# Four graph layers in one kernel: groups of 2, 15 x 4 and 2 graphs, and a first stage of group 1 on tiles of its own

### Which function is being tuned?

```python
def _softmax(x, axis=-1):
    return jax.nn.softmax(x, axis=axis)
def _layernorm(x, axis=-1, eps=1e-05):
    m = jnp.mean(x, axis=axis, keepdims=True)
    v = jnp.var(x, axis=axis, keepdims=True)
    return (x - m) / jnp.sqrt(v + eps)
# x (64, 128, 256), adj (128, 128), all float32
def _L0_gnn_ref(x, adj, weight, bias):
    y = jnp.einsum('nm,bmd->bnd', adj, x)
    return jnp.einsum('bnd,do->bno', y, weight) + bias
def _L1_gnn_ref(x, W, a, beta, mask):
    h = jnp.einsum('bnc,cf->bnf', x, W)
    s1 = jnp.einsum('bnf,f->bn', h, a[:256, 0])
    s2 = jnp.einsum('bnf,f->bn', h, a[256:, 0])
    e = jax.nn.leaky_relu(s1[:, :, None] + s2[:, None, :], negative_slope=0.2)
    att = jax.nn.softmax(e * mask[None, :, :], axis=2)
    return jax.nn.elu(jnp.einsum('bij,bjf->bif', att, h) + beta * h)
def _L2_gnn_ref(x, w_qkv, w_proj, b_proj, ln_gamma, ln_beta, attn_mask):   # 8 heads of 32
    ...  # q, k, v = x @ w_qkv; masked softmax(q k^T * scale) v
    o = o @ w_proj + b_proj
    ...  # ln = layernorm(o) * ln_gamma + ln_beta
    return o + ln
def _L3_gnn_ref(x, in_mat, out_mat, w3_w, w3_b, u3_w, u3_b, w4_w, w4_b, w5_w, w5_b, u5_w, u5_b):
    h = x
    for _ in range(3):
        a_in = jnp.einsum('nm,bmd->bnd', in_mat, h)
        a_out = jnp.einsum('nm,bmd->bnd', out_mat, h)
        av = jnp.concatenate([a_in, a_out], axis=-1)
        z = jax.nn.sigmoid(_lin(av, w3_w, w3_b) + _lin(h, u3_w, u3_b))
        r = jax.nn.sigmoid(_lin(av, w4_w, w4_b) + _lin(h, u3_w, u3_b))
        hv = jnp.tanh(_lin(av, w5_w, w5_b) + _lin(r * h, u5_w, u5_b))
        h = (1.0 - z) * h + z * hv
    return h
x = _layernorm(x + _L0_gnn_ref(x, adj, ...))
x = _layernorm(x + _L1_gnn_ref(x, ..., adj))
x = _layernorm(x + _L2_gnn_ref(x, ..., adj))
x = _layernorm(x + _L3_gnn_ref(x, adj, adj, ...))
```

### Which lines change?

The first and the last group hold two graphs, the 15 between them four, so there are 17 groups. Every part works on the graphs that its group has. The first stage of group 1 runs in the gate stage's PSUM banks (GP) and on tiles that the gate stage or the store use later (ht, hv, a_hi and a_lo, res, x3_kept), with its own small tiles and load; the counts of semaphores follow from that. x3 of group 0 is turned into GQ instead of MP. The order of each engine now has three parts: a head, with every entry naming its group after @ and the weight preparation as entries of its own, a body that is the former list, played for iterations 2 to 11, and a tail, again with named groups. Two raw weights are loaded to ht0 instead of PT1.

```diff
 G = 4
-NG = B // G
+SIZES = (2,) + 15 * (4,) + (2,)
...
+    c_y.0@0 c_y.1@0 c_y.0@1 c_y.1@1 c_out0.0@0 c_out0.0@1 c_out0.1@1 c_x1t.0@0 c_x1t.1@0 c_x1t.0@1 c_x1t.1@1 c_h.0@0
+    c_h.1@0 c_h.0@1 c_s2@0 c_h.1@1 c_h.2@1 c_h.3@1 c_s2@1 c_et@0 c_hp.0@0 c_et@1 c_y.0@2 c_hp.0@1 c_hp.1@1 m_x2t.0@0
+    m_x2t.1@0 m_k.0@0 m_k.1@0 m_v.0@0 m_q.0@0 m_q.1@0 m_score.0@0 m_score.1@0 c_y.1@2 m_turn.0@0 m_turn.1@0
+    m_mix.0@0 m_turn.2@0 m_turn.3@0 m_mix.1@0 c_out0.0@2 m_proj.0@0 m_x2t.0@1 m_x2t.1@1 c_out0.1@2 m_k.0@1 m_k.1@1
...
 VECTOR_ORDER = """
+    c_ylo.0@0 c_ylo.1@0 c_ylo.0@1 c_ylo.1@1 c_x1sum.0@0 c_stats.0@0 c_x1sum.0@1 c_stats.0@1 c_x1sum.1@1 c_stats.1@1
+    layer1_weights c_x1lo.0@0 c_x1lo.1@0 c_x1lo.0@1 c_x1lo.1@1 att_weights c_scores@0 c_scores@1 c_erd@0 gate_sums
+    c_erd@1 c_eluin.0@0 c_eluout.0@0 c_stats.2@0 c_eluin.0@1 c_eluin.1@1 m_x2lo.0@0 m_x2lo.1@0 m_klo.0@0 m_klo.1@0
...
-SYNC_ORDER = "c_load+3 m_spread+2 g_store+0"
-AHEAD = 4
+SYNC_ORDER = """
+    c_load@1 c_load@2 c_load@0 m_spread@0 c_load@3 m_spread@1 m_spread@2 c_load@4 g_store@0 m_spread@3 g_store@1
+    |
+    c_load+3 m_spread+2 g_store+0
+    |
+    c_load@15 m_spread@14 g_store@12 c_load@16 m_spread@15 g_store@13 m_spread@16 g_store@14 g_store@15 g_store@16
+"""
+BODY = range(2, 12)
...
+        class FirstStage:
+            def __init__(self, name, ps, xin, x1, chi, clo, hs, mn):
+                self.ps, self.xin, self.x1, self.chi, self.clo, self.hs, self.mn = ps, xin, x1, chi, clo, hs, mn
+                self.e = mn[:, 0:2, :].rearrange("p a (b n) -> p (a b) n", b=2)
+                self.et = mn[:, 2:4, :].rearrange("p a (b n) -> p (a b) n", b=2)
+                self.s12 = sb(name + "_s12", [128, G, 2])
+                self.emax, self.enm, self.eden, self.erd = (sb(f"{name}_{n}", [128, G]) for n in ("emax", "enm", "eden", "erd"))
+                self.ln = ln_tiles(name + "_ln")
+        ASIDE = 1
+        c_own = FirstStage("c", CP, xin, x1, chi, clo, hs, mn)
+        c_aside = FirstStage("ca", GP, as_nodes(ht), as_nodes(hv), ahi, alo, res, x3_kept)
+        def first_stage(g):
+            return c_aside if g == ASIDE else c_own
...
+        def pairs(g):
+            return first(g) // 2
...
+        def through(g):
+            return 0 if g == ASIDE else ASIDE if g == ASIDE + 1 else g
...
+        def turned(g):
+            return GQ if g == 0 else MP
...
-        def run(order, parts, iterate, prepare={}):
-            table = []
-            for entry in order.split():
-                what, ahead = entry.split("+")
+        def run(order, parts, setup={}):
+            head, body, tail = (entries.split() for entries in order.split("|"))
+            def play(what, g):
                 name, _, k = what.partition(".")
-                table.append((parts[name], (int(k),) if k else (), int(ahead), prepare.get(what)))
-            most = AHEAD
-            def iteration(g):
-                for part, k, ahead, ready in table:
-                    if not isinstance(g, int) or 0 <= g + ahead < NG:
-                        part(g + ahead, *k)
-                    if isinstance(g, int) and g + ahead == 0 and ready:
-                        ready()
-            for g in range(-most, 1):
-                iteration(g)
-            for g in range(1, NG):
-                iteration(g)
+                parts[name](g, *((int(k),) if k else ()))
+            def play_all(entries):
+                for entry in entries:
+                    what, _, g = entry.partition("@")
+                    if g:
+                        play(what, int(g))
+                    else:
+                        setup[what]()
+            play_all(head)
+            for g in BODY:
+                for entry in body:
+                    what, ahead = entry.split("+")
+                    play(what, g + int(ahead))
+            play_all(tail)
...
-        raw_3 = [raw(PT[1], 0), raw(PT[1], 1)]
+        raw_3 = [raw(ht0, 0), raw(ht0, 1)]
...
-                if later(g):
-                    sp.wait_ge(y_mm, KB * g)
-                    sp.wait_ge(xb_done, g)
-                    sp.dma_start(xin[:, :, :], x[bass.ds(g * G, G)].rearrange("g n d -> n g d")).then_inc(x_loaded, 16)
+                if g == ASIDE:
+                    sp.dma_start(c_aside.xin[:, all_of(g), :], x[first(g):first(g + 1)].rearrange("g n d -> n g d")).then_inc(aside_loaded, 16)
+                elif later(g):
+                    sp.wait_ge(y_mm, KB * through(g))
+                    sp.wait_ge(xb_done, through(g))
+                    sp.dma_start(xin[:, all_of(g), :], x[first(g):first(g + 1)].rearrange("g n d -> n g d")).then_inc(x_loaded, 16)
 
...
             def c_rstd_part(g, n):
-                if n >= 2 or later(g):
-                    pool.wait_ge(c_done, 4 * g + n - 1)
-                rstd(4 * g + n, two(n % 2), c_ln, c_stats, c_ve, c_pow, c_nm, c_rstd)
+                i, tiles = n % 2, first_stage(g).ln
+                if n < 2:
+                    if c_pair_before(g, i):
+                        pool.wait_ge(c2_done, c_pair_before(g, i))
+                    rstd(pairs(g) + i, two(i), tiles, c1_stats, c1_ve, c1_pow, c1_nm, c1_rstd)
+                else:
+                    pool.wait_ge(c1_done, pairs(g) + i + 1)
+                    rstd(pairs(g) + i, two(i), tiles, c2_stats, c2_ve, c2_pow, c2_nm, c2_rstd)
...
             def y(g, k_):
+                c = first_stage(g)
                 if not later(g) and k_ == 0:
                     pe.wait_ge(ld_adjt, 16)
-                pe.wait_ge(x_loaded, 16 * (g + 1))
-                if later(g):
-                    pe.wait_ge(el_sum, 2 * g)
-                times_adj(CP, xin, k_).then_inc(y_mm, 1)
+                if g == ASIDE:
+                    pe.wait_ge(aside_loaded, 16)
+                else:
+                    pe.wait_ge(x_loaded, 16 * max(g, 1))
+                if through(g):
+                    pe.wait_ge(el_sum, pairs(through(g)))
+                times_adj(g, c.ps, c.xin, k_).then_inc(y_mm, 1)
 
             def out0(g, i):
+                c = first_stage(g)
...
             def x2t(g, k_):
-                pe.wait_ge(c_done, 4 * g + 4)
-                if later(g):
+                pe.wait_ge(c2_done, pairs(g + 1))
+                if g == 1:
+                    pe.wait_ge(o_biased, pairs(g))
+                elif later(g):
                     pe.wait_ge(ht0_set, g)
                     pe.wait_ge(h0_hi, g)
-                turn_nodes(MP, x2, k_).then_inc(x2t_mm, 1)
+                turn_nodes(g, MP, x2, k_).then_inc(x2t_mm, 1)
...
             def x3t(g):
-                pe.wait_ge(m_done, 2 * g + 2)
+                pe.wait_ge(m_done, pairs(g + 1))
                 for k_ in range(KB):
-                    last = turn_nodes(MP, x3, k_)
+                    last = turn_nodes(g, turned(g), x3, k_)
                 last.then_inc(x3t_mm, 1)
...
             def a_lo_part(g, n):
                 k_ = n % KB
                 dve.wait_ge(a_hi, step(g, n) + 1)
-                dve.tensor_tensor(alo[:, k_, :, :], feat(GP)[:, k_, :, :], ahi[:, k_, :, :], ALU.subtract).then_inc(a_lo, 1)
+                dve.tensor_tensor(alo[:, k_, all_of(g), :], feat(GP)[:, k_, all_of(g), :], ahi[:, k_, all_of(g), :], ALU.subtract).then_inc(a_lo, 1)
...
-            def features(ps, o, w, hi, lo, start=True, stop=True, again=False):
+            def features(g, ps, o, w, hi, lo, start=True, stop=True, again=False):
                 cols = slice(o * 128, o * 128 + 128)
                 for k_ in range(KB):
-                    last = three(pe, ps[:, o, :], (w[0][:, k_, cols], w[1][:, k_, cols]),
-                                 (flat(hi, k_), flat(lo, k_)), start and k_ == 0, stop and k_ == KB - 1, again)
+                    last = three(pe, ps[:, o, 0:SIZES[g] * N], (w[0][:, k_, cols], w[1][:, k_, cols]),
+                                 (flat(g, hi, k_), flat(g, lo, k_)), start and k_ == 0, stop and k_ == KB - 1, again)
                 return last
```

More of the change, by code:

```diff
@@ L227, in later, with first, all_of, count @@
         def later(g):
-            return not (isinstance(g, int) and g == 0)
+            return g > 0
+        def first(g):
+            return sum(SIZES[:g])
+        def all_of(g):
+            return slice(0, SIZES[g])
+        def pairs(g):
+            return first(g) // 2
+        def count(g):
+            return SIZES[g] // 2
+        def through(g):
+            return 0 if g == ASIDE else ASIDE if g == ASIDE + 1 else g
+        def c_pair_before(g, i):
+            for e in range(through(g) - 1, -1, -1):
+                if e != ASIDE and i < count(e):
+                    return pairs(e) + i + 1
+            return 0
+        def pair_before(g, i):
+            for e in range(g - 1, -1, -1):
+                if i < count(e):
+                    return pairs(e) + i + 1
+            return 0
+        def norm(g, n):
+            return 2 * pairs(g) + n // 2 * count(g) + n % 2
+        def norm_before(g, n):
```

(121 more changed lines are left out.)

499 lines of the change are left out of this document (356 added, 143 removed).

### What did one profiled run look like?

How to read it: one execution, slowest core, us unless ns; L and a number is a source line. 1 busy time by engine, 2 the same in 40 slices (tenths; PEclk the granted TensorE clock), 3 DMA queues, 4 the chain that set the end, 5 groups by cost and what they waited for, 6 DMA issues and landing times.

```text
span 1466.8 us, 27588 instructions
## 1 busy us (share of the span) xinstructions
PE 1389.7 (95%) x9152; PEld 1169.4 (80%) x9152; DVE 1129.1 (77%) x3633; ACT 981.6 (67%) x2620; POOL 574.5 (39%) x843
## 2 busy tenths in 40 slices
PE   4667999999999999999999999999999999999986
PEld 4556888888888888888888888888888888877874
DVE  4555887878788787878878787887878788786654
ACT  3363867767595766758586775858677585866643
POOL 2235243533434353443435244344524433452400
PEclk8779999999999999999999999999999999999998
DMA  5101002020110202010020201002020200101000
GB/s 154 41 4 38 7 1 59 1 59 1 30 30 1 59 2 58 1 30 30 1 59 1 59 1 39 21 2 58 1 59 1 49 11 5 40 1 44 1 15 15
DMA packets 32077, 39.92 MB, mean 27 GB/s; under 512 B 2752, under 2 KB 23744, under 8 KB 31936
## 3 DMA queue, kind: packets, MB, share of 16 engines
q1 hardware_dynamic: 31936, 38.16, 10.4%
HBM read 12.98 MB, written 8.39 MB: 15 GB/s over the span
## 4 chain that ended last, share of the span: by engine, by line
PE 92%; DVE 3%; ACT 2%; issue 1%; POOL 1%; DMA 0%; SPq 0%; ACTq 0%; POOLq 0%; DVEq 0%
PE GQ L253 10%; PE GQ L255 9%; PE GQ L254 9%; PE GP L253 6%; PE GP L255 6%; PE GP L254 6%; PE GP L932 6%; PE MP L253 4%; PE MP L255 4%; PE MP L254 4%; PE MP L1021 4%; PE MP L1035 4%; PE GQ L1107 3%; PE CP L253 2%; PE MP L1043 2%; PE CP L254 2%
## 5 line engine op out<-in xcount | busy, mean ns | idle before, releaser
L428 POOL TENSOR_TENSOR p<-p,prd 128x512 f32<-128x512 f32 x128 | 144.0, 1125 | 286.2 <-DVE prd L796 286.2
L533 ACT ACTIVATE p<-p,pnm 128x128 f32<-128x128 f32 x512 | 199.0, 398 | 13.7 <-DVE pnm L790 13.7
L253 PE MATMUL GQ<-a_lo,w_hi 128*128 128x512 f32 x384 | 159.6, 416 | 0.0
L255 PE MATMUL GQ<-a_hi,w_hi 128*128 128x512 f32 x384 | 152.1, 396 | 0.0
L254 PE MATMUL GQ<-a_hi,w_lo 128*128 128x512 f32 x384 | 151.3, 394 | 0.0
L593 ACT ACTIVATE hv<-GP,bias_v 128x512 f32<-128x512 f32 x96 | 65.9, 686 | 90.7 <-PE GP L255 90.7
L786 DVE CUSTOM_DVE_ANT_0 p<-MP,mask 128x128 f32<-128x128 f32 x512 | 118.4, 287 | 4.8 <-issue 4.7
L863 DVE SCALAR_TENSOR_TENSOR hv<-zt,hv 128x512 f32<-128x512 f32 x96 | 95.3, 993 | 22.9 <-ACT zt L588 19.0
L377 POOL TENSOR_TENSOR gln_ve<-gln_mv,eps 128x4 f32<-128x4 f32 x16 | 3.2, 202 | 275.9 <-DVE gln_mv L697 275.9
L578 ACT ACTIVATE rt<-GQ,bias_r 128x512 f32<-128x512 f32 x96 | 65.5, 682 | 66.9 <-PE GQ L255 66.9
L533 ACT ACTIVATION_READ_ACCUMULATOR p<-p,pnm 128x1 f32 x512 | 100.9, 197 | 0.0
(11 more groups left out here) (194 smaller groups left out, 4606.9 us busy)
## 6 DMA issues: line engine op xcount, KB each, us to landing
kd_both<-k_both SPq DMA_DIRECT2D x64, 256.0 KB, 4.3
xin<-in_x SPq DMA_DIRECT2D x16, 512.0 KB, 4.7
out<-res SPq DMA_DIRECT2D x16, 512.0 KB, 3.2
p<-in_w SPq DMA_DIRECT2D x2, 256.0 KB, 4.8
p<-in_wqkv SPq DMA_DIRECT2D x2, 256.0 KB, 6.1
pt<-in_w SPq DMA_DIRECT2D x2, 256.0 KB, 3.4
hn<-in_w SPq DMA_DIRECT2D x2, 256.0 KB, 4.2
rt<-in_w SPq DMA_DIRECT2D x2, 256.0 KB, 4.7
```

Source lines behind the costliest of these rows:

```text
L253: pe.matmul(dst, lhs[0], rhs[1], start=start, stop=False, skip_group_check=again)
L255: return pe.matmul(dst, lhs[0], rhs[0], start=False, stop=stop, skip_group_check=again)
L428: pool.tensor_tensor(p, p, prd[b % 2][:, block_heads(k_)].unsqueeze(2).to_broadcast((128, HB, N)), ALU.mult).then_inc(sc_norm, 1)
L533: last = act.activation(p[:, h_, :], p[:, h_, :], ACT.Exp, bias=pnm[b % 2][:, h_:h_ + 1], scale=SCALE, accum_out=pden[b % 2][:, h_:h_ + 1])
```

### How fast was the old version?

| | before |
|---|---|
| median of 3 runs | 1467.8 us (1467.74 to 1471.15) |
| the profiled execution's own time | 1468.72 us |
| its span | 1466.8 us |
| busy: PE, PEld | 1389.7 us (95%), 1169.4 us (80%) |
| busy: DVE, ACT, POOL | 1129.1, 981.6, 574.5 us |
| PE matmuls | 9152 |
| mean granted clock of TensorE | 0.978 |

### What was expected?

TensorE was taken to bound the kernel from 180 us on, leaving idle at both ends to win: -10 - 12 - 5 - 1.5 + 1 + 2 = -25.5, from 1467.8 to 1442 us, range 1426 to 1457.

### What happened to the run time?

Slower: a run takes 0.65% more time than it did.

| | before | changed |
|---|---|---|
| median | 1470.1 us (5 runs, 1467.74 to 1471.15) | 1479.46 us (5 runs, 1476.69 to 1481.65) |
| ratio | | 1.0065, 95% interval 1.0055 to 1.0076 |
| span of the profiled execution | 1466.8 us | 1474.9 us |
| PE busy | 1389.7 us | 1392.9 us |

A forecast was written before the change was run, and what follows sets the result against it.

The forecast's parts named there:

- What bounds the middle: From 180 us on, TensorE was said to bound the kernel and never idle.
- 22 us less idle: Head: TensorE was to lose 10 us of idle in the first stretch and 12 in the second.
- 5 for the clock: First two stretches: of about 16 us of slow TensorE clock, 5 were to be given back.
- 10 us less in the first 57.9 us: Start of the kernel: TensorE's 28.6 us of idle were to shrink by 10; input and weight loads stay.
- 12 less in the next 73.3 us: Second stretch of the head: TensorE's 26.5 us of idle were to shrink by 12.
- group 1's first stage would run in gaps of group 0: Head: group 1's first stage, on its own banks and tiles, was to run in the gaps of group 0's chain.
- took the gate weights off this chain: Head: gate weights were to leave group 0's serial chain, where a reciprocal behind weight preparation on VectorE cost a 17.7 us wait.
- halve the chain: Head: two graphs in group 0 were to halve each tile of its serial chain.
- 1.5 less for the closing: End of the kernel: closing normalisation and store, with 10.3 us of TensorE idle, were to lose 1.5 with two graphs.
- 1 more for the gate steps: Last gate stage: half the matmul work to hide the same handoffs was to add 1 us.
- The strongest way to slower: Halved matmuls take a full issue slot, some 0.23 us each: 48 us instead of 2, giving 1488 us; slower had chance 0.07.
- The 2 us allowed for them: Small groups: 204 matmuls of a group become twice as many narrow ones, adding 2 us.

### Why was the prediction wrong?

The main cause of the measured 9.4 us is the last group of two graphs. From the moment at which 50 graphs are stored, the last 14 take 262.5 us instead of 254.3, 8.2 us more. The loss stays when the tail is played by the body's list (262.7 us) and when only the sizes are changed (1479.69 us in all, 262.7 for the last 14 graphs). With the last group left out the kernel is 48.4 to 49.1 us faster, where two graphs at the steady rate are 42.5: 5.8 to 6.6 us go with that group. The other 1.6 of the 8.2 stay without it (213.4 us for the last 12 of 62 graphs, 211.8 in the kernel before). Nothing makes up for the loss, because the head comes out even: 50 graphs are stored at 1212.4 us instead of 1212.5.

**What bounds the middle.** That TensorE is never idle in the middle held: about 85.06 us between stores in both kernels.

**The head: 22 us less idle and 5 for the clock were forecast, and 0.1 us came.** The step that failed is the 22 us of idle, 24 of the 35 us between forecast and result: over the first 400 us TensorE idles 57.9 us instead of 55.7. In parts: the forecast had 10 us less in the first 57.9 us, and there it idles 30.5 us instead of 28.6. It had 12 less in the next 73.3 us, and these came, 15.0 instead of 26.5. But from 131 to 361 us it idles 12.4 us instead of 0.7, and for this the sum had no term at all: it took for granted that nothing is lost behind the two first stretches. The clock gave about what was forecast: busy time times the share of the clock not granted is 11.1 us in these two stretches (0.85 and 0.88) instead of 15.6 (0.77 and 0.81), 4.5 of the 5. The 0.1 us are what is left of 2.2 us more idle and 2.3 us less busy time (1154.5 us up to 50 graphs instead of 1156.8).

The first stretch: the forecast assumed that group 1's first stage would run in gaps of group 0. An engine works its list in order, and TensorE's list has group 1's products ahead of group 0's next one, while their data are loaded behind all weights. TensorE waited 16.2 us for them, and group 0's product with w0 started at 25.9 instead of 12.6 us; its attention normaliser on GpSimd ran at 47.6 instead of 38.7. With that load issued early the kernel took 1473.64 us, and with one copy on ScalarE also moved ahead of four weight copies 1470.36. So two places in the orders cost 9.1 us by the medians, 8.3 against the kernel before as timed beside each. The forecast also took the gate weights off this chain. Their sums stayed on it, on VectorE ahead of group 1's reciprocal, 3.5 us of the changed kernel's chain of waits:

```profile
47.71 0.48 DVE bias_z L962
...
50.50 0.70 DVE ht L969
51.23 0.19 DVE ca_erd L1049
```

Two graphs in group 0 were also to halve the chain. With only the sizes changed TensorE idles 60.7 us in the first 400 instead of 55.7, and 50 graphs stand at 1214.4 us. The tiles are halved, their time isn't. VectorE in the last gate steps of the kernel before and of the changed one (busy us, mean ns):

```profile
L863 DVE SCALAR_TENSOR_TENSOR hv<-zt,hv 128x512 f32<-128x512 f32 x6 | 4.2, 692 | 0.4
```

```profile
L1166 DVE SCALAR_TENSOR_TENSOR hv<-zt,hv 128x256 f32<-128x256 f32 x6 | 2.5, 425 | 0.2
```

Half the elements take 425 ns of 692: 267 ns are saved, and of the 425 about 158 are a part that doesn't shrink. The Trainium skill, "VectorE: DVE Perf Modes", section on the TRN2 errata, says that VectorE and ScalarE operations that read SBUF pay a fixed cost per instruction, and gives (N+151)/0.96 ns for a float32 tensor_tensor. An estimate by that formula is 691 ns for 512 elements and 424 for 256; the trace agrees, with 690 and 424 for the tensor_tensor beside these rows and the same within 1 ns for this operation. How much of the idle in the head comes from this part wasn't isolated.

The stretch from 131 to 361 us: the small group is on TensorE until 169 us (its last turn of h starts at 168.5), beside groups of four. Up to there TensorE idles 4.7 us, in the kernel before 0.7. With the small group moved to the middle, its passage cost 20.6 us, 14.4 of them idle. There is less matmul work in such an iteration while the chains of the large groups beside it are as long as ever; that this causes the idle is an inference, as no run took a chain away. The larger part has another source. Behind 223 us only groups of four are on TensorE, and the changed kernel idles 7.2 us up to 361. With only the sizes changed, the body's list throughout and no first stage on tiles of its own, TensorE is busy from 218 to 360 us without a gap. So these 7 us go with the order of the head or with group 1's first stage set aside, and not with the size of the group. They stay when the two delays are removed: that kernel idles 6.2 us less than the kernel before in the first stretch and 13.0 less in the second, but 11.1 from 131 to 361 us.

**The end: 1.5 less for the closing, 1 more for the gate steps.** The closing gained more than forecast: 7.0 us from the end of the last matmuls instead of 10.3, so 3.3. The gate steps were mis-sized. The turns of h that close a gate step stand 19.1 and 19.5 us apart in the kernel before, 11.0 and 12.2 in the changed one. Chain of waits, kernel before:

```profile
1417.21 0.66 PE GQ L1107 x4
...
1436.34 0.66 PE GQ L1107 x4
...
1455.80 0.67 PE GQ L1107 x4
```

and changed:

```profile
1444.23 0.44 PE GQ L1425 x2
...
1455.24 0.44 PE GQ L1425 x2
...
1467.45 0.45 PE GQ L1425 x2
```

Half of 19.3 is 9.65, so the two steps cost 1.4 and 2.6 us beyond their share; within the second the granted clock is at 0.50 for some 3 us, where 16 matmuls start 0.21 us apart instead of 0.12, which is about 1.5 of the 2.6. The group ahead lost too: from 1373.9 to 1436.0 us TensorE idles 5.5 us, with an attention stage of half size beside the gates; the kernel before idles 3.7 in the like iteration, from 1336.9 to 1400.5, with one of full size. Over the last 14 graphs the 8.2 us divide into 2.7 of idle (24.1 instead of 21.4) and 5.5 more busy time for the same products (238.4 instead of 232.9). About 3.3 of the busy part is slow clock: 0.97 of 56.7 us and 0.94 of 26.1, where the kernel before has 1.00 until the last matmul. The slow clock isn't the small group's alone: with that group left out the clock is 0.97 from 1296 to 1359 us, about 1.8 us of 60.9 busy ones, and this is as much as the 1.6 us that stay without the group. The other 2 us of busy time weren't isolated.

**Narrow matmuls.** The strongest way to slower, a full issue slot for each halved matmul (48 us), did not happen. In the changed kernel's timeline they start 0.11 to 0.12 us apart, half of the 0.23 of the wide ones in the kernel before (1440.09, 1440.32, 1440.55, 1440.79):

```profile
1447.95 0.28 PE L519 MATMUL GQ<-a_lo,w_hi 128*128 128x256 f32 x1
1448.07 0.28 PE L520 MATMUL GQ<-a_hi,w_lo 128*128 128x256 f32 x1
1448.18 0.28 PE L521 MATMUL GQ<-a_hi,w_hi 128*128 128x256 f32 x1
```

The 2 us allowed for them were rather too little. PE's busy time over the whole span rose by 3.2 us, though slow clock in it fell by about 1.2 (4.5 less in the head, 3.3 more at the end): the same columns took an estimated 4 to 5 us more. Whether the matmuls themselves or the ends of shorter bursts cost this wasn't isolated. So slower was named with the wrong mechanism: at the end the traces show idle (2.7 us) and slow clock (3.3), and no issue slot of full length.

**What stays open.** How much a first stage of group 1 set aside is worth under a group 0 of four graphs was not run, nor which part of the head causes the idle behind 223 us. With the delays of the head removed 50 graphs are stored 6.9 us before the kernel before (1205.6 us, early load) and 5.5 (1207.0, copy moved too, in the profile of its slowest run); the last 14 graphs then take 263.2 and 264.6 us instead of 254.3.

### What carries over to other kernels?

Before making the first or last tile of a pipeline smaller, split each stage's step into what shrinks with it and what doesn't. Here an operation on half of the elements took 425 of 692 ns instead of 346, a gate step of half size took 11.0 to 12.2 us instead of 9.65, and one small group in the middle, beside full ones in every stage, cost 20.6 us beyond its work. When a list is reordered so that a second group fills the first one's gaps, ask of each new entry when its operand lands: an entry that waits stops all behind it, in this case 16.2 us for a load issued behind all weights. Don't stop at the stretch in which a gain is expected: here 11.5 us of idle were gained in one and 11.7 lost in the next. Compare two pipelines at the same amount of finished work, as here at 50 graphs; the totals alone hid that the head was even and the end slower.

### What did the runs show of the hardware?

TensorE's granted clock dropped twice to the lower of its two levels (1.2 instead of 2.4 GHz) near the end of the changed kernel, from 1433 to 1436 and from 1457 to 1460 us. In the 16 us before the second drop TensorE was busy 12.9 us:

```profile
1440.00:1456.00 16.00, 12.88 (x98) 11.46 (x98) 8.92 (x23) 8.76 (x21) 0.00 (x0) 1.00 0.05 18
1457.00:1460.00 3.00, 3.00 (x16) 3.00 (x16) 0.42 (x1) 0.32 (x1) 0.00 (x0) 0.50 0.00 0
```

In the last gate stage of the kernel before, busy 50.2 of 56.0 us, it stayed at 1.00. And an earlier start isn't wholly kept: the first product with w0 began 8.3 us sooner with the early load and the kernel ended 4.0 to 5.8 us sooner. Its granted clock was 0.61 between 13 and 26 us, where the changed kernel, nearly idle there, had 1.00; that this is what ate the rest was not isolated:

```profile
13.00:26.00 13.00, 7.73 (x40) 7.32 (x40) 6.23 (x19) 4.52 (x9) 4.58 (x8) 0.61 0.77 227
```
